# Causal attention: diagonal key blocks of a long and a short group of query tiles in common chunks

## Chip, cores and metric

One Trainium2 chip, one of its cores. The metric is device time in microseconds (us) of one execution. The engines are named as in the profile: PE is the TensorE matmul queue, PEld its weight loads, DVE VectorE, ACT ScalarE, POOL GpSimd, SP the queue that issues the DMAs.

## What is computed

`x` has shape (4, 2048, 256). After a layer norm come a causal attention of 16 heads of 16 columns and a mixture-of-experts feed-forward with LoRA, both added to `x`. The attention, which the change concerns, is

```python
R = |pos_q - pos_k|
R_hat = (1 + exp(v)) / (1 + exp(v - w * R))          # per head
scores = relu(q @ k.T) * R_hat, keys behind the query masked
attn = softmax(scores / sqrt(16)); ctx = attn @ v    # then ctx @ Wo + bo
```

A batch entry and a head make a **unit**: 64 units, each 2048 queries by 2048 keys of which the lower triangle counts.

## The kernel before

Three programs run one after the other: a small table of `R_hat` by distance, the feed-forward with the q, k and v projections, and the attention (`attention`, from L502), which is the second part of the span.

**Tiles and groups.** The 16 query tiles (128 queries each) of a unit form four groups `q` of four tiles `r` (`QUAD` = 4). Tile t = 4q + r needs t + 1 key blocks of 128 keys, so group 3 has 58 blocks, group 0 has 10, group 2 has 42 and group 1 has 26: 136 in a unit. `order` (L545) takes the groups as 3, 0, 2, 1.

**Slots.** Scores are made slot by slot: a slot is one tile and up to 1024 keys; a unit has 24. PE computes a slot's scores (`score`, L862) into one of two pairs of PSUM banks, and may start slot s only when DVE has finished slot s - 2 (`scaled`, L861). DVE multiplies by the decay, takes the row maximum and writes `rows` (`scale`, L800; a small read of the accumulator ends it), and once a tile is complete subtracts the maximum (`less_max`, L809), one slot later. POOL then masks the diagonal block (L734).

**Chunks.** The way back goes chunk by chunk. `transposed(c)` (L865) transposes the chunk's blocks with PE (L877) into one of three PSUM banks, ACT takes the exponential of the bank in one instruction (`exponent`, L743, through the helper of L741), and `output(c)` (L883) multiplies by the values (L892). The stationary operand there is the 32-column `vx`, and block (q, r, k) goes to the 32-partition **strip** `r` of the accumulator bank, columns of group q. So four blocks of different `r` use four different quarters of the array's columns.

**Which blocks make a chunk (L553 to L555).** Key block k of group q is needed by the tiles r with k <= 4q + r. While k <= 4q all four tiles need it, and the chunk has four blocks. The three last key blocks are needed by r = 1, 2, 3, by r = 2, 3, and by r = 3; the last two lists are joined in one chunk:

```python
blocks = [[(k, r) for r in range(QUAD) if k <= t0 + r] for k in range(t0 + QUAD)]
chunks += [(u, q, b) for b in blocks[:-2] + [blocks[-2] + blocks[-1]]]
```

Group q thus has 4q + 1 full chunks, one with strips 1, 2, 3 and one with strips 2, 3, 3: 36 chunks in a unit, 8 of them with three blocks.

**Order on PE (L922 to L947).** For each chunk c: its transposes; then the slots that are due (`slots_after[c]`, L597 to L609: as long as the key blocks made stay within `LEAD` = 76 of those transposed); after every fourth chunk a **batch** of four `output`s, of chunks c - 5 to c - 2 (`batch_after`, L579; 576 batches); and at few places a `folded` (the unit's accumulator transposed back, L900), `ctx_transposed` and `project` (the output projection, L907 and L918). ACT evacuates the accumulator half by half (`accumulated`, L749): groups 3 and 0, then 2 and 1. `folded` on ACT (L757) is one copy of 512 columns.

Of the kernel before, what the change touches and what calls it, by code (L numbers as in the profile page):

```python
# [8 lines left out]
ACT = mybir.ActivationFunctionType  # L9

P = 128
# [490 lines left out]
def attention(nc, q_parts, k_parts, v_dram, y_dram, table, wo, ident, out):  # L502

    ctx = ExitStack()
    with ctx:  # L505
# [36 lines left out]
        inv_done, normed = sem("inv_done"), sem("normed")  # L542
        projected = sem("projected")

        order = [q for i in range(NQ // 2) for q in (NQ - 1 - i, i)]  # L545
        tiles, slots, chunks = [], [], []
        for u in range(NU):
            for q in order:
                for r in range(QUAD):
                    t = QUAD * q + r  # L550
                    slots += [(len(tiles), k, min(SLOT, (t + 1) * P - k)) for k in range(0, (t + 1) * P, SLOT)]
                    tiles.append((u, q, r))
                t0 = QUAD * q  # L553
                blocks = [[(k, r) for r in range(QUAD) if k <= t0 + r] for k in range(t0 + QUAD)]
                chunks += [(u, q, b) for b in blocks[:-2] + [blocks[-2] + blocks[-1]]]  # L555
        NS, NC = len(slots), len(chunks)
        tile_at = {uqr: n for n, uqr in enumerate(tiles)}
        first_slot = [next(s for s, x in enumerate(slots) if tiles[x[0]][0] == u) for u in range(NU)]
        last_slot = first_slot[1:] + [NS]
        last_slot = [s - 1 for s in last_slot]  # L560
        first_chunk = [next(c for c, x in enumerate(chunks) if x[0] == u) for u in range(NU)]
        last_chunk = [c - 1 for c in first_chunk[1:] + [NC]]
        chunk_at = {(u, q, k): c for c, (u, q, blocks) in enumerate(chunks) for k, r in blocks}
        last_of_quad = {(u, q): c for c, (u, q, blocks) in enumerate(chunks)}
        ends_tile = lambda s: s + 1 == NS or slots[s + 1][0] != slots[s][0]
        key_blocks = [0]
        for n, k0, kn in slots:
# [2 lines left out]
        def row_free(s):  # L570
            n, k0, kn = slots[s]
            u, q, r = tiles[n]
            return chunk_at[u - 1, q, (k0 + kn) // P - 1] if u else -1

        freed = [max([-1] + [row_free(x) for x in range(max(0, s - 8), s)]) for s in range(NS)]

# [5 lines left out]
        evac_after, fold_after, ctx_after, proj_after = {}, {}, {}, {}  # L582
        for u in range(NU):
            for half in range(2):
                c = output_at[last_of_quad[u, order[2 * half + 1]]]
                evac_after.setdefault(min(c + LAG_E, NC - 1), []).append((u, half))
            fold_after.setdefault(min(c + LAG_F, NC - 1), []).append(u)
        evacs_before = {c: sum(output_at[last_of_quad[u, order[2 * half + 1]]] < c for u in range(NU) for half in range(2)) for c in batch_after}
# [8 lines left out]
        slots_after, made = {-1: []}, 0  # L597
        while key_blocks[made] <= LEAD:
            slots_after[-1].append(made)
            made += 1  # L600
        made_at = {-1: made}
        t_blocks = 0
        for c in range(NC):
            slots_after[c] = []
            while made < NS and key_blocks[made] <= t_blocks + LEAD and row_free(made - 2) < c:
                slots_after[c].append(made)
                made += 1
            t_blocks += len(chunks[c][2])
            made_at[c] = made  # L609
        assert made == NS  # L610
        norm_before, add_after = {}, {}
# [28 lines left out]
        def bank_of(kind, i):  # L640
            return ps[:, 4 + ring_at[kind, i] % NTB, :]
# [95 lines left out]
        @block.scalar  # L737
        def _(act_e):
            def read(kind, i, dst, src, func, scale=1.0):
                act_e.wait_ge(t_psum, ring_at[kind, i] + 1)  # L740
                nc.scalar.activation(dst, src, func, scale=scale).then_inc(t_read, 1)  # L741

            def exponent(c):  # L743
                m = len(chunks[c][2])
                if c >= NPROB:
                    act_e.wait_ge(pv_done, c - NPROB + 1)
                read("chunk", c, probs[c % NPROB][:, 0:m * P], bank_of("chunk", c)[:, 0:m * P], ACT.Exp, SM_SCALE)

            def accumulated(u, half):  # L749
                q0, q1 = sorted(order[2 * half:2 * half + 2])  # L750
                if u >= 2 and half == 0:
                    act_e.wait_ge(t_psum, ring_at["fold", u - 2] + 1)
                act_e.wait_ge(pv_done, max(batch_after[output_at[last_of_quad[u, order[2 * half + 1]]]]) + 1)
                nc.scalar.activation(o_parts[u % 2][:, q0:q1 + 1:q1 - q0, :], ps[:, ACC, :].rearrange("p (q c) -> p q c", c=P)[:, q0:q1 + 1:q1 - q0, :],
                                     ACT.Copy).then_inc(o_done, 1)

            def folded(u):  # L757
                if u >= 2:
                    act_e.wait_ge(normed, u - 1)
                read("fold", u, o_t[u % 2][:].rearrange("p t c -> p (t c)"), bank_of("fold", u), ACT.Copy)  # L760

            def ctx_in(b, g, d):
                n = b * GB + g
                if n >= 2 and d == 0:
                    act_e.wait_ge(t_psum, ring_at["proj", (n // GB if n % GB >= 2 else b - 1, (n - 2) % GB, 1)] + 1)
# [82 lines left out]
        def _(pe):  # L848
            mm = nc.tensor.matmul
            pe.wait_ge(consts, 2)  # L850

            def score(s, i):
                n, k0, kn = slots[s]
                u, q, r = tiles[n]
                t, k = QUAD * q + r, k0 + i * G
                wd = min(G, kn - i * G)
                if i == 0:
                    if s == first_slot[u]:
                        pe.wait_ge(qk_in[u % 2], 16 * LOADS * (u // 2 + 1))
                    if s >= 2:  # L860
                        pe.wait_ge(scaled, s - 1)  # L861
                ins = mm(ps[:, 2 * (s % 2) + i, 0:wd], qx[u % 2][:, t * P:(t + 1) * P], kx[u % 2][:, k:k + wd], start=True, stop=True)  # L862
                if (i + 1) * G >= kn:
                    ins.then_inc(s_psum, 1)

            def transposed(c):
                u, q, blocks = chunks[c]
                n = tile_at[u, q, QUAD - 1]
                if blocks[0][0] == 0:
                    pe.wait_ge(row_done, n + 1)  # L870
                if blocks[-1][0] >= QUAD * q:
                    pe.wait_ge(diag_done, n + 1)
                wait_for_bank(pe, "chunk", c)
                pieces = [(s, i) for s in slots_after[c] for i in range((slots[s][2] + G - 1) // G)]
                bank = bank_of("chunk", c)
                for i, (k, r) in enumerate(blocks):
                    last = nc.tensor.transpose(bank[:, i * P:(i + 1) * P], rows[q][:, r, k * P:(k + 1) * P], ident[:])  # L877
                    if i + 1 == len(blocks):
                        last.then_inc(t_psum, 1)
                for s, i in pieces:  # L880
                    score(s, i)

            def output(c):  # L883
                u, q, blocks = chunks[c]
                if blocks[0][0] == 0:
                    if c == first_chunk[u]:
                        pe.wait_ge(vx_done, u + 1)
# [3 lines left out]
                for i, (k, r) in enumerate(blocks):  # L891
                    last = mm(ps[r * QW:(r + 1) * QW, ACC, q * P:(q + 1) * P], vx[u % 2][:, k, :], probs[c % NPROB][:, i * P:(i + 1) * P],  # L892
                              start=(k == 0), stop=(k == QUAD * q + r))
                last.then_inc(pv_done, 1)

            def folded(u):
# [25 lines left out]
            for s in slots_after[-1]:  # L922
                for i in range((slots[s][2] + G - 1) // G):
                    score(s, i)
            for c in range(NC):
                transposed(c)
                for k in batch_after.get(c, ()):
                    output(k)
                if c == NC - 1:
# [112 lines left out]
```

## Times and profile before

| | before |
|---|---|
| time, median of 3 runs | 4098.67 us (4098.4 to 4099.44) |
| profiled execution, its own time | 4097.44 us |
| its span, first to last instruction | 4095.7 us |
| mean granted PE clock | 0.993 of full |
| PE busy | 3916.2 us (96%) |
| DVE busy | 2800.9 us (68%) |
| ACT busy | 1690.9 us (41%) |
| POOL busy | 842.9 us (21%) |

The busy shares are means over two parts of the span, the feed-forward up to about 1650 us and the attention behind it, in which the engines are loaded differently. A matmul's end is modelled, and matmuls overlap in the array: what a matmul costs in a stream is read from the distance between starts, not from its duration.

### The profile page before, as it was taken

Reading aid. Unit: us, or ns where it says so; the run is one execution under the profiler, and the core shown is the slowest. Engines: PE = TensorE matmul, PEld = TensorE weight load, DVE = VectorE, ACT = ScalarE, POOL = GpSimd, SP = SyncE. Lnnn points to the kernel's source line nnn. Section 1 sums busy time; section 2 is a strip of 40 time slices with the busy share of each in tenths; the row PEclk is TensorE's granted clock in tenths of the full one; section 3 lists DMA queues with packets and bytes.
Section 4 is the critical chain, followed back from the end, with each engine's and each line's share of the span. In section 5 each row is a group of like instructions: output and inputs, shape, how many; then the busy total and the mean of one; then the engine's idle time right before and its main releaser. Section 6 shows DMA issues by size and latency. Waiting matters only on the chain. (4 is left out here: it accounts for less than half of the span.)

```text
span 4095.7 us, 88280 instructions
## 1 busy us (share of the span) xinstructions
PE 3916.2 (96%) x34048; PEld 2660.4 (65%) x34048; DVE 2800.9 (68%) x5593; ACT 1690.9 (41%) x3217; POOL 842.9 (21%) x1486
## 2 busy tenths in 40 slices
PE   5999999999999999699999999999999999999998
PEld 2555555555555555477777777777777777777777
DVE  3444444444444443499999988889888889888886
ACT  2222222222222221155555555555555555555554
POOL 1333333333333333011111111111111111111110
PEclk9999999999999999799999999999999999999999
DMA  3100100110100000321222212222222223222221
GB/s 97 32 31 31 31 31 31 31 31 31 31 31 31 31 26 26 118 59 52 62 63 63 60 59 71 68 66 80 61 74 70 60 70 84 62 64 64 74 70 36
DMA packets 111171, 221.11 MB, mean 54 GB/s; under 512 B 8160, under 2 KB 85472, under 8 KB 102624
## 3 DMA queue, kind: packets, MB, share of 16 engines
q1 hardware_dynamic: 106672, 210.29, 17.5%
q8 instruction: 245, 4.01, 0.4%
q10 hardware_dynamic: 4144, 5.91, 0.4%
q14 instruction: 110, 0.90, 0.1%
HBM read 165.70 MB, written 50.47 MB: 53 GB/s over the span
## 5 line engine op out<-in xcount | busy, mean ns | idle before, releaser
L741 ACT ACTIVATE probs<-ps_attn 128x512 f32<-128x512 f32 (+1 forms) x2304 | 1244.8, 573 | 1022.3 <-PE ps_attn L877 996.5
L877 PE MATMUL ps_attn<-ident,rows 128*128 128x128 f32 x8704 | 1222.6, 276 | 0.2 <-ACT probs L741 0.2
L877 PEld LDWEIGHTS ps_attn<-ident,rows 128*128 128x128 f32 x8704 | 984.0, 141 | 225.0 <-issue 90.0
L800 DVE CUSTOM_DVE_ANT_0 rows<-ps_attn,factor 128x1024 f32<-128x1024 f32 (+7 forms) x1024 | 1006.2, 983 | 170.1 <-PE ps_attn L862 164.4
L862 PE MATMUL ps_attn<-kx,qx 128*128 128x512 bf16 (+3 forms) x2560 | 714.2, 350 | 125.2 <-DVE row_max L800 94.7
L809 DVE TENSOR_SCALAR rows<-rows,row_max 128x1664 f32<-128x1664 f32 (+15 forms) x1024 | 800.2, 782 | 0.0
L734 POOL TENSOR_SCALAR_AFFINE_SELECT rows<-rows 128x128 f32<-128x128 f32 x1024 | 299.7, 293 | 2033.3 <-DVE rows L809 2033.3
L892 PE MATMUL ps_attn<-probs,vx 128*32 128x128 f32 x17408 | 677.3, 276 | 0.0
L892 PEld LDWEIGHTS ps_attn<-probs,vx 128*32 128x32 f32 x17408 | 522.5, 109 | 174.3 <-issue 173.3
L369 DVE TENSOR_TENSOR act<-ps,silu_w 128x512 f32<-128x512 f32 x256 | 175.1, 689 | 641.1 <-POOL silu_w L185 641.1
L185 POOL TENSOR_TENSOR silu_w<-silu,weightT 128x512 f32<-128x512 f32 x256 | 338.4, 1322 | 1075.6 <-ACT silu L254 1075.6
L800 DVE CUSTOM_DVE_ANT_0 rows<-ps_attn,factor,row_max 128x640 f32<-128x640 f32 (+7 forms) x512 | 416.5, 814 | 89.4 <-PE ps_attn L862 88.5
L254 ACT ACTIVATE silu<-ps 128x512 f32<-128x512 f32 x256 | 152.9, 597 | 649.3 <-PE ps L443 501.2
L862 PEld LDWEIGHTS ps_attn<-kx,qx 128*128 128x128 bf16 x2560 | 235.8, 98 | 208.4 <-DVE row_max L800 160.1
L443 PE MATMUL ps<-loraT,b_sb 128*128 128x512 f32 x512 | 261.4, 592 | 0.0
L442 PE MATMUL ps<-xnT,wg_sb 128*128 128x512 f32 x512 | 242.2, 596 | 5.5 <-DVE b_sb L359 5.5
L447 PE MATMUL ps<-loraT,b_sb 128*128 128x512 f32 x512 | 240.8, 593 | 1.2 <-DVE act L369 1.2
L442 PE MATMUL ps<-xnT,wu_sb 128*128 128x512 f32 x512 | 240.6, 592 | 0.0
L464 PE MATMUL ps<-wd_sb,both 128*128 128x256 f32 x1024 | 231.4, 379 | 0.0
L456 PE MATMUL ps<-act,a_sb 128*128 128x512 f32 x512 | 222.3, 592 | 0.0
L464 PEld LDWEIGHTS ps<-wd_sb,both 128*128 128x128 f32 x1024 | 194.6, 190 | 33.3 <-issue 7.6
L194 POOL TENSOR_TENSOR both<-act 128x512 f32<-128x512 f32 x128 | 184.0, 1443 | 27.5 <-DVE act L369 27.5
(97 smaller groups left out, 2328.5 us busy)
## 6 DMA issues: line engine op xcount, KB each, us to landing
factor<-table SPq DMA_DIRECT2D x64, 1024.0 KB, 19.2
qx<-q_parts SPq DMA_DIRECT2D x64, 384.0 KB
kx<-k_parts SPq DMA_DIRECT2D x128, 192.0 KB
q_parts<-parts SPq DMA_DIRECT2D x96, 128.0 KB
k_parts<-parts SPq DMA_DIRECT2D x96, 128.0 KB
x_sb<-x SPq DMA_DIRECT2D x16, 512.0 KB, 3.9
v_dram<-v_sb SPq DMA_DIRECT2D x16, 512.0 KB, 3.8
y_dram<-y_sb SPq DMA_DIRECT2D x16, 512.0 KB, 2.9
```

Of the source, the lines that this page charges most:

```text
L185: nc.gpsimd.tensor_tensor(silu_w[:, n % 3, :], silu[:, n % 3, :], weightT[i][:, s, :], ALU.mult).then_inc(silu_w_done, 1)
L442: mm(out, w[:, d, cols], xnT[i][:, d, :], start=(d == 0), stop=False)
L443: last = mm(out, b[:, cols], loraT[i][:, 0, a, :], start=False, stop=True)
L447: last = mm(out, b[:, cols], loraT[i][:, 1, a, :], start=False, stop=True, skip_group_check=True)
L464: mm(out, both[:, f, tile], wd_sb[:, f, :], start=(f == 0), stop=False)
L734: nc.gpsimd.affine_select(out=diag, in_=diag, compare_op=ALU.is_ge, fill=MASKED, base=0, pattern=[[-1, P]], channel_multiplier=1).then_inc ...
L741: nc.scalar.activation(dst, src, func, scale=scale).then_inc(t_read, 1)
L800: nc.vector.tensor_tensor_reduce(out=rows[q][:, r, k0:k0 + kn], in0=ps[:, 2 * (s % 2):2 * (s % 2) + 2, :].rearrange("p a b -> p (a b)")[:, ...
L809: nc.vector.tensor_scalar(row, row, 0.0, top[:, s % NTOP:s % NTOP + 1], ALU.max, ALU.subtract).then_inc(row_done, 1)
L862: ins = mm(ps[:, 2 * (s % 2) + i, 0:wd], qx[u % 2][:, t * P:(t + 1) * P], kx[u % 2][:, k:k + wd], start=True, stop=True)
L877: last = nc.tensor.transpose(bank[:, i * P:(i + 1) * P], rows[q][:, r, k * P:(k + 1) * P], ident[:])
L892: last = mm(ps[r * QW:(r + 1) * QW, ACC, q * P:(q + 1) * P], vx[u % 2][:, k, :], probs[c % NPROB][:, i * P:(i + 1) * P], start=(k == 0), s ...
```

## The change

Groups are taken in pairs, (3, 0) and (2, 1). The full chunks of both groups come first; then three chunks hold the diagonal remainders of both. The short group's tile r uses strip 3 - r in place of r. Remainder i of the long group (strips i to 3) is joined with remainder 4 - i of the short one, which then fills the strips i - 1 down to 0. A unit has 34 chunks, all of four blocks, each block in a strip of its own.

Core of the diff:

```diff
-        order = [q for i in range(NQ // 2) for q in (NQ - 1 - i, i)]
+        NH = NQ // 2
+        pairs = [(NQ - 1 - i, i) for i in range(NH)]
+        strip = lambda q, r: r if q >= NH else QUAD - 1 - r
...
-                t0 = QUAD * q
-                blocks = [[(k, r) for r in range(QUAD) if k <= t0 + r] for k in range(t0 + QUAD)]
-                chunks += [(u, q, b) for b in blocks[:-2] + [blocks[-2] + blocks[-1]]]
+                    chunks += [(u, half, [(q, r, k) for r in range(QUAD)]) for k in range(QUAD * q + 1)]
+                chunks += [(u, half, [(q, r, QUAD * q + i) for q, i in zip(pair, (i, QUAD - i)) for r in range(i, QUAD)]) for i in range(1, QUAD)]
...
-            while made < NS and key_blocks[made] <= t_blocks + LEAD and row_free(made - 2) < c:
+            while made < NS and (key_blocks[made] <= progress + LEAD or c == NC - 1) and (made < 2 or row_free(made - 2) <= c):
                 made += 1
...
+            slots_after[c] = next_slots(c, QUAD * (c + 1))
...
-                read("chunk", c, probs[c % NPROB][:, 0:m * P], bank_of("chunk", c)[:, 0:m * P], ACT.Exp, SM_SCALE)
+                read("chunk", c, probs[c % NPROB][:], bank_of("chunk", c), ACT.Exp, SM_SCALE)
...
-                read("fold", u, o_t[u % 2][:].rearrange("p t c -> p (t c)"), bank_of("fold", u), ACT.Copy)
+                nc.scalar.activation(o[:, 0:NH], bank[:, 0:NH, ::-1, :], ACT.Copy)
+                nc.scalar.activation(o[:, NH:NQ], bank[:, NH:NQ], ACT.Copy).then_inc(t_read, 1)
...
-                for i, (k, r) in enumerate(blocks):
-                    last = mm(ps[r * QW:(r + 1) * QW, ACC, q * P:(q + 1) * P], vx[u % 2][:, k, :], probs[c % NPROB][:, i * P:(i + 1) * P],
-                              start=(k == 0), stop=(k == QUAD * q + r))
+                for q, r, k in blocks:
+                    a = strip(q, r)
+                    last = mm(ps[a * QW:(a + 1) * QW, ACC, q * P:(q + 1) * P], vx[u % 2][:, k, :], probs[c % NPROB][:, a * P:(a + 1) * P],
+                              start=(k == 0 and q >= NH), stop=(k == QUAD * q + r), skip_group_check=(q < NH))
```

The pacing of the slots counts the blocks of the current chunk as done (`QUAD * (c + 1)`), where before they counted from the next one on. A mixed chunk waits for the masks of both groups; `row_free`, the tables of the last chunk of a half and the evacuation follow the new lists. The copy out of the fold becomes two of 256 columns, since the short groups' tiles come back in reversed order.

## Rows read from the trace of the kernel before

**Rows 1.** The page: the span.

```profile
span 4095.7 us, 88280 instructions
```

**Rows 2.** Busy time of each engine in a long stretch of the attention.

```profile
core 0: us, PE busy (x) PEld busy (x) DVE busy (x) ACT busy (x) POOL busy (x), PEclk, DMA share, GB/s
1740.00:4000.00 2260.00, 2172.98 (x27938) 1698.99 (x27927) 2022.78 (x4066) 1250.02 (x2408) 307.86 (x1042) 1.00 0.23 66
```

**Rows 3.** Waits in the attention, 1740 to 4000 us: total, times, longest.

```profile
ACT probs L741 <- PE ps_attn L877: 918.3, 882, 2.4
DVE rows L800 <- PE ps_attn L862: 216.4, 367, 1.3
...
PEld ps_attn L862 <- DVE row_max L800: 141.8, 247, 1.0
```

**Rows 4.** Groups by shape: busy, mean of one, idle before, releaser.

```profile
L877 PE MATMUL ps_attn<-ident,rows 128*128 128x128 f32 x8704 | 1222.6, 276 | 0.2 <-ACT probs L741 0.2
L741 ACT ACTIVATE probs<-ps_attn 128x512 f32<-128x512 f32 x1792 | 1018.2, 597 | 692.6 <-PE ps_attn L877 681.6 <-PE ps_attn L892 0.5 <-issue 0.2
...
L892 PE MATMUL ps_attn<-probs,vx 128*32 128x128 f32 x17408 | 677.3, 276 | 0.0
...
L741 ACT ACTIVATE probs<-ps_attn 128x384 f32<-128x384 f32 x512 | 249.9, 489 | 329.7 <-PE ps_attn L877 314.9
...
L754 ACT ACTIVATE o_parts<-ps_attn 128x256 f32<-128x256 f32 x128 | 48.4, 378 | 0.7 <-PE ps_attn L892 0.7
```

**Rows 5.** Timeline of PE in a unit: start, duration, line, count [idle before].

```profile
3490.67 0.49 PE L877 MATMUL ps_attn<-ident,rows 128*128 128x128 f32 x3
3491.71 0.61 PE L862 MATMUL ps_attn<-kx,qx 128*128 128x512 bf16 x2 [0.56 <-DVE row_max L800]
3492.25 1.08 PE L892 MATMUL ps_attn<-probs,vx 128*32 128x128 f32 x32
3493.26 1.31 PE L877 MATMUL ps_attn<-ident,rows 128*128 128x128 f32 x10
3494.41 0.59 PE L862 MATMUL ps_attn<-kx,qx 128*128 128x512 bf16 x2
...
3506.91 1.08 PE L892 MATMUL ps_attn<-probs,vx 128*32 128x128 f32 x30
3507.92 1.09 PE L877 MATMUL ps_attn<-ident,rows 128*128 128x128 f32 x8
...
3509.83 0.60 PE L877 MATMUL ps_attn<-ident,rows 128*128 128x128 f32 x4
3511.20 0.39 PE L862 MATMUL ps_attn<-kx,qx 128*128 128x512 bf16 x1 [0.77 <-DVE row_max L800]
3511.51 1.28 PE L892 MATMUL ps_attn<-probs,vx 128*32 128x128 f32 x30
3512.73 0.55 PE L877 MATMUL ps_attn<-ident,rows 128*128 128x128 f32 x3
...
3514.37 0.61 PE L877 MATMUL ps_attn<-ident,rows 128*128 128x128 f32 x4
3515.15 0.61 PE L862 MATMUL ps_attn<-kx,qx 128*128 128x512 bf16 x2 [0.17 <-DVE row_max L800]
```

**Rows 6.** Timeline of PE up to 3013.84 and up to 3013.90 us.

```profile
3013.38 0.64 PE L892 MATMUL ps_attn<-probs,vx 128*32 128x128 f32 x14
...
3013.38 0.79 PE L892 MATMUL ps_attn<-probs,vx 128*32 128x128 f32 x18
```

**Rows 7.** Timeline of DVE: first slots of two units, then group 0.

```profile
3459.13 1.22 DVE L800 CUSTOM_DVE_ANT_0 rows<-ps_attn,factor 128x1024 f32<-128x1024 f32 x1
...
3495.32 1.22 DVE L800 CUSTOM_DVE_ANT_0 rows<-ps_attn,factor 128x1024 f32<-128x1024 f32 x1
...
3509.51 1.28 DVE L809 TENSOR_SCALAR rows<-rows,row_max 128x2048 f32<-128x2048 f32 x1
3510.71 0.42 DVE L800 CUSTOM_DVE_ANT_0 rows<-ps_attn,factor 128x256 f32<-128x256 f32 x1
```

More of the change, by code:

```diff
@@ L543, in attention @@
         projected = sem("projected")
-        order = [q for i in range(NQ // 2) for q in (NQ - 1 - i, i)]
+        NH = NQ // 2
+        pairs = [(NQ - 1 - i, i) for i in range(NH)]
+        strip = lambda q, r: r if q >= NH else QUAD - 1 - r
         tiles, slots, chunks = [], [], []
         for u in range(NU):
[L548 to L552, printed above, removed]
-                t0 = QUAD * q
-                blocks = [[(k, r) for r in range(QUAD) if k <= t0 + r] for k in range(t0 + QUAD)]
-                chunks += [(u, q, b) for b in blocks[:-2] + [blocks[-2] + blocks[-1]]]
+            for half, pair in enumerate(pairs):
+                for q in pair:
+                    for r in range(QUAD):
+                        t = QUAD * q + r
+                        slots += [(len(tiles), k, min(SLOT, (t + 1) * P - k)) for k in range(0, (t + 1) * P, SLOT)]
+                        tiles.append((u, q, r))
+                    chunks += [(u, half, [(q, r, k) for r in range(QUAD)]) for k in range(QUAD * q + 1)]
+                chunks += [(u, half, [(q, r, QUAD * q + i) for q, i in zip(pair, (i, QUAD - i)) for r in range(i, QUAD)]) for i in range(1, QUAD)]
         NS, NC = len(slots), len(chunks)
+        assert all(sorted(strip(q, r) for q, r, k in blocks) == list(range(QUAD)) for u, half, blocks in chunks)
         tile_at = {uqr: n for n, uqr in enumerate(tiles)}
@@ L562, in attention @@
         last_chunk = [c - 1 for c in first_chunk[1:] + [NC]]
-        chunk_at = {(u, q, k): c for c, (u, q, blocks) in enumerate(chunks) for k, r in blocks}
-        last_of_quad = {(u, q): c for c, (u, q, blocks) in enumerate(chunks)}
+        chunk_at = {(u, *block): c for c, (u, half, blocks) in enumerate(chunks) for block in blocks}
+        last_of_half = {(u, half): c for c, (u, half, blocks) in enumerate(chunks)}
         ends_tile = lambda s: s + 1 == NS or slots[s + 1][0] != slots[s][0]
@@ L572, in row_free @@
             u, q, r = tiles[n]
-            return chunk_at[u - 1, q, (k0 + kn) // P - 1] if u else -1
+            return max(chunk_at[u - 1, q, r, k] for k in range(k0 // P, (k0 + kn) // P)) if u else -1
         freed = [max([-1] + [row_free(x) for x in range(max(0, s - 8), s)]) for s in range(NS)]
@@ L584, in attention @@
             for half in range(2):
-                c = output_at[last_of_quad[u, order[2 * half + 1]]]
+                c = output_at[last_of_half[u, half]]
                 evac_after.setdefault(min(c + LAG_E, NC - 1), []).append((u, half))
             fold_after.setdefault(min(c + LAG_F, NC - 1), []).append(u)
-        evacs_before = {c: sum(output_at[last_of_quad[u, order[2 * half + 1]]] < c for u in range(NU) for half in range(2)) for c in batch_after}
+        evacs_before = {c: sum(output_at[last_of_half[u, half]] < c for u in range(NU) for half in range(2)) for c in batch_after}
         for b in range(B):
@@ L595, in attention, with next_slots @@
                     proj_after.setdefault(min(c + 19 + 8 * half, NC - 1), []).append((b, g, half))
[L597 to L602, printed above, removed]
-        for c in range(NC):
-            slots_after[c] = []
-            while made < NS and key_blocks[made] <= t_blocks + LEAD and row_free(made - 2) < c:
-                slots_after[c].append(made)
-                made += 1
-            t_blocks += len(chunks[c][2])
+        made, made_at = 0, {}
+        def next_slots(c, progress):
+            nonlocal made
+            first = made
+            while made < NS and (key_blocks[made] <= progress + LEAD or c == NC - 1) and (made < 2 or row_free(made - 2) <= c):
+                made += 1
+            return range(first, made)
+        slots_first, slots_after = next_slots(-1, 0), {}
+        for c in range(NC):
+            slots_after[c] = next_slots(c, QUAD * (c + 1))
             made_at[c] = made
@@ L743, in exponent @@
             def exponent(c):
-                m = len(chunks[c][2])
                 if c >= NPROB:
                     act_e.wait_ge(pv_done, c - NPROB + 1)
-                read("chunk", c, probs[c % NPROB][:, 0:m * P], bank_of("chunk", c)[:, 0:m * P], ACT.Exp, SM_SCALE)
+                read("chunk", c, probs[c % NPROB][:], bank_of("chunk", c), ACT.Exp, SM_SCALE)
             def accumulated(u, half):
-                q0, q1 = sorted(order[2 * half:2 * half + 2])
+                q1, q0 = pairs[half]
                 if u >= 2 and half == 0:
                     act_e.wait_ge(t_psum, ring_at["fold", u - 2] + 1)
-                act_e.wait_ge(pv_done, max(batch_after[output_at[last_of_quad[u, order[2 * half + 1]]]]) + 1)
+                act_e.wait_ge(pv_done, max(batch_after[output_at[last_of_half[u, half]]]) + 1)
                 nc.scalar.activation(o_parts[u % 2][:, q0:q1 + 1:q1 - q0, :], ps[:, ACC, :].rearrange("p (q c) -> p q c", c=P)[:, q0:q1 + 1:q1 - q0, :],
@@ L759, in folded @@
                     act_e.wait_ge(normed, u - 1)
-                read("fold", u, o_t[u % 2][:].rearrange("p t c -> p (t c)"), bank_of("fold", u), ACT.Copy)
+                act_e.wait_ge(t_psum, ring_at["fold", u] + 1)
+                o, bank = o_t[u % 2][:].rearrange("p (q r) c -> p q r c", r=QUAD), bank_of("fold", u).rearrange("p (q r c) -> p q r c", r=QUAD, c=QW)
+                nc.scalar.activation(o[:, 0:NH], bank[:, 0:NH, ::-1, :], ACT.Copy)
+                nc.scalar.activation(o[:, NH:NQ], bank[:, NH:NQ], ACT.Copy).then_inc(t_read, 1)
             def ctx_in(b, g, d):
@@ L850, in _, with scores @@
             pe.wait_ge(consts, 2)
-            def score(s, i):
+            def scores(s):
                 n, k0, kn = slots[s]
                 u, q, r = tiles[n]
[L855 to L864, printed above, removed]
@@ L866, in transposed @@
-            def transposed(c):
[L867 to L872, printed above, removed]
-                wait_for_bank(pe, "chunk", c)
-                pieces = [(s, i) for s in slots_after[c] for i in range((slots[s][2] + G - 1) // G)]
-                bank = bank_of("chunk", c)
-                for i, (k, r) in enumerate(blocks):
[L877 to L881, printed above, removed]
+                if s == first_slot[u]:
+                    pe.wait_ge(qk_in[u % 2], 16 * LOADS * (u // 2 + 1))
@@ new lines, in scores @@
+                if s >= 2:
+                    pe.wait_ge(scaled, s - 1)
+                at = (QUAD * q + r) * P
+                for i, k in enumerate(range(k0, k0 + kn, G)):
+                    wd = min(G, k0 + kn - k)
+                    last = mm(ps[:, 2 * (s % 2) + i, 0:wd], qx[u % 2][:, at:at + P], kx[u % 2][:, k:k + wd], start=True, stop=True)
+                last.then_inc(s_psum, 1)
+            def transposed(c):
+                u, half, blocks = chunks[c]
+                for q in sorted({q for q, r, k in blocks}):
+                    n = tile_at[u, q, QUAD - 1]
+                    if blocks[0][2] == 0:
+                        pe.wait_ge(row_done, n + 1)
+                    if blocks[-1][2] >= QUAD * q:
+                        pe.wait_ge(diag_done, n + 1)
+                wait_for_bank(pe, "chunk", c)
+                for q, r, k in blocks:
+                    at = strip(q, r) * P
+                    last = nc.tensor.transpose(bank_of("chunk", c)[:, at:at + P], rows[q][:, r, k * P:(k + 1) * P], ident[:])
+                last.then_inc(t_psum, 1)
@@ L883, in output @@
             def output(c):
[L884 to L887, printed above, removed]
+                u, half, blocks = chunks[c]
+                if c == first_chunk[u]:
+                    pe.wait_ge(vx_done, u + 1)
                 if c == min(batch_after[output_at[c]]) and evacs_before[output_at[c]]:
@@ L890, in output @@
                 pe.wait_ge(t_read, read_count["chunk", c])
-                for i, (k, r) in enumerate(blocks):
-                    last = mm(ps[r * QW:(r + 1) * QW, ACC, q * P:(q + 1) * P], vx[u % 2][:, k, :], probs[c % NPROB][:, i * P:(i + 1) * P],
-                              start=(k == 0), stop=(k == QUAD * q + r))
+                for q, r, k in blocks:
+                    a = strip(q, r)
+                    last = mm(ps[a * QW:(a + 1) * QW, ACC, q * P:(q + 1) * P], vx[u % 2][:, k, :], probs[c % NPROB][:, a * P:(a + 1) * P],
+                              start=(k == 0 and q >= NH), stop=(k == QUAD * q + r), skip_group_check=(q < NH))
                 last.then_inc(pv_done, 1)
@@ L920, in project @@
                 last.then_inc(t_psum, 1)
-            for s in slots_after[-1]:
-                for i in range((slots[s][2] + G - 1) // G):
-                    score(s, i)
+            for s in slots_first:
+                scores(s)
             for c in range(NC):
                 transposed(c)
+                for s in slots_after[c]:
+                    scores(s)
                 for k in batch_after.get(c, ()):
```

## The prediction

> **What bounds the kernel now.** I read the page first: the span of 4095.7 us [rows 1] has two parts, and only the attention is changed. The stretch view of the attention comes next: of 2260 us PE is busy 2173 (96%) and DVE 2023 (90%), ACT half, POOL a seventh [rows 2]. So PE sets the pace, and DVE is close behind: whatever is taken from PE soon meets DVE. The waits say the same from both sides [rows 3]: ACT waits for PE's transposes 918 us, which costs nothing; DVE waits for PE's scores 216 us; and PE's score loads wait for DVE 142 us. The last is real loss, because PE is the bound.
>
> The timeline of one unit shows how both lie. The first slots of two units without an output projection are 3495.32 - 3459.13 = 36.19 us apart [rows 7]. In it PE runs without a gap but at a few slots, read by distances of starts, with a transpose at 0.11 us: three transposes take 3491.71 - 3490.67 = 1.04 instead of 0.33 us, a stall of 0.71; four take 3511.20 - 3509.83 = 1.37 instead of 0.44, a stall of 0.93; four take 3515.15 - 3514.37 = 0.78, a stall of 0.34 [rows 5]. With about 0.2 in two smaller ones that is **2.2 us of stall a unit**, so PE's own work is 34.0 us. (The bracketed idle times are smaller, since a modelled end hides part of the gap.) DVE's own work in such a unit is at least 0.895 x 36.19 = 32.4 us [rows 2, 7].
>
> **What a block costs in a batch.** A batch of 32 matmuls (16 blocks, two passes each) takes 3493.26 - 3492.25 = 1.01 us; one of 30 (15 blocks: three full chunks and strips 1, 2, 3) takes 3507.92 - 3506.91 = 1.01 too; but another of 30 (strips 2, 3, 3 and three full chunks) takes 3512.73 - 3511.51 = 1.22 [rows 5]. Not the number of blocks counts but the fullest strip: four blocks in strip 3 give 1.01, five give 1.22, so a block holds its strip for 0.21 to 0.22 us while the other strips run beside it. Per batch, some 0.14 us (1.01 - 4 x 0.218) come on top, and around it the scores before it last 3492.25 - 3491.71 = 0.54 instead of about 0.43 us and the ten transposes behind it 1.15 instead of 1.09 [rows 5]: 0.31 us a batch in all.
>
> **The change part by part.**
> - *Strips.* Before, strip 3 has the most blocks: 16 + 4 + 12 + 8 = 40 a unit. After, all strips have 34. Six blocks less on the longest strip, 6 x 0.218 = 1.31 us a unit, **-84 us** in 64 units. All of it lies on PE, the engine that bounds.
> - *Batches.* 2304 chunks become 2176, so 576 batches become 544: 32 x 0.31 = **-10 us**.
> - *Transposes and scores.* 8704 transposes and 17408 output matmuls [rows 4] before and after; the slots and their matmuls too. Nothing.
> - *ACT.* 1792 exponentials at 597 ns and 512 at 489 ns [rows 4] are 1268 us; 2176 at 597 are 1299. The fold's copy as two of 256 columns (378 ns each by the evacuation's row [rows 4]) costs 2 x 378 - 597 = 0.16 us a unit, 10 us. 41 us more on an engine that is busy 55% and waits for PE 918 us [rows 2, 3]. Nothing, but for 0.2 us at the last fold, which is on the tail.
> - *Strip order.* A short group's blocks come in strip order 3, 2, 1, 0, right behind a chunk that ended with strip 3. Whether PE can go on with other strips while one is taken decides the price. It can: in the batch that begins at 3013.38 the first 14 starts are a full chunk and strips 1, 2, 3; the next chunk has strips 2, 3, 3, so only two strips are free for it, yet 18 have started 0.06 us later [rows 6]. The two extra ones can only be strips 0 and 1 of the chunk behind. So the order costs at most the skew of four starts, some 0.02 us at a reversal, below 0.1 us a unit: 0 to +6 us. I take 0, the row being of this same loop.
> - *New waits.* A mixed chunk waits for the masks of the short group too; its first full chunk waited for them already. The long group's remainders are transposed one to two chunks later than before, and its rows are rewritten only some six chunks behind that. Neither ends last. No DMA moves.
> - *Stalls.* Slots come due at a steady 4 blocks a chunk. Counting chunks, group 0's four small slots now fall due as two and two behind neighbouring chunks (before one, two, one behind three), so the fourth stands one chunk, 0.44 us, earlier; the 0.34 stall goes, because the slot behind has one more chunk. DVE's part there is fixed: 1.20 us for subtracting the long row's maximum (3510.71 - 3509.51), then the small tile [rows 7]. With 34 chunks the batch falls differently in odd and even units, while before 36 kept it in place. Walking the slots of two such units, each PE step at its distance and each DVE step at its own, I get stalls of 2.1 us where the batch lies ahead of the small slots (0.75 and 1.15 at two of them, 0.2 at another) and 1.0 us where it lies among them, as it then gives DVE the time. The large stall of 0.71 in group 1 goes, because the slots ahead of it come due a chunk earlier, so DVE no longer sits idle before them. Mean 1.55 against 2.2: -0.65 a unit, -42 us. Units with a projection in them (half of them) stall less today, so I take two thirds: **-28 us**. The ends: all stalls gone, -141; DVE gives back what PE gains, +94. I take the value near the walk, since the same walk over the unit of before gives its 0.93 and its 0.71 to within 0.15.
>
> **Sum.** -84 - 10 - 28 = -122 us on the profiled execution's own 4097.4 us: 3975.4. The median of the runs shown is 1.2 us above that execution: **3976.6, say 3977 us**. A unit would then take 36.19 - 1.46 - 0.45 = 34.3 us, with DVE 94% busy.
>
> **Rivals.**
> 1. *DVE becomes the bound.* PE's own work falls to 34.0 - 1.46 = 32.5 us a unit, DVE's is at least 32.4 [rows 2, 7]. Two engines so equal, coupled by two slots only, can't both be full; the stalls could grow by 0.8 us a unit instead of falling, taking back 51 of the 94: 4098 - 43 = 4055. For it: DVE's work comes unevenly (group 0 needs 3.8 us for ten blocks by the timeline's steps, where the mean block has 0.24). Against: today's DVE idles 216 us in the same units, often right before the places where PE stalls. 0.14.
> 2. *A waiting strip holds up the others.* If a block can't pass one that waits for its strip, blocks start 0.055 us apart and every return to a strip that is not yet free is paid. Before, a group's remainders pay 0.05 + 0.11 + 0.16 = 0.32 us, 0.65 for a pair of groups; after, the reversals of a pair pay 0.16 + 0.11 + 0.05 + 0.05 + 0.16 = 0.54. The gain shrinks to 0.11 x 128 = 14 us and the batches' 10: 4075. The batch of 1.22 speaks against it: by this rule it would take 15 x 0.055 + 0.16 + 0.14 = 1.12, and rows 6 show the passing itself. 0.04. The Trainium skill has such a rule ("TensorE: Matmul & The Clock Gate", section "Step-by-step: what each phase is for"): only weight loads are pulled ahead, matmuls stay in program order. The trace disagrees as far as different strips go.
> 3. *Slower.* The place is group 0: if DVE arrives there late, as it does when PE needs less time for the chunks ahead, PE waits at the second and the fourth small slot in full. The walk has DVE 0.5 to 0.8 us behind at that point; each further 1 us of lag is 1 us of stall in each unit. Today's stalls there are 1.1 us. They would have to reach 2.6 to cancel the gain; at 3.1 the time is 4098 + 32 = 4130. Since a stall also lets DVE catch up, the lag doesn't add up from unit to unit. 0.05.
>
> That the change does not do what it says I can exclude nearly: the chunk lists can be counted (34, four strips each), and the rows give the strip its price. What remains, 0.77, is the forecast, with its own range of 3940 to 4015.
>
> **Range and chances.** A difference of under 0.2% (8 us) can't be told from none here. The range runs from 3940 (stalls down to 0.9 us a unit, -84, with the -94 would be 3920; I leave out the lowest part, since DVE would then be 98% busy) up to 4040, which takes in the upper end of the strip order and of stalls that stay or grow by half a microsecond a unit. Left out are most of rival 1 and rivals 2 and 3. Faster by over 0.2%: 0.93 (forecast, rival 2, nearly all of rival 1); within: 0.03; slower: 0.04.
>
> **What would show it.** In the profile after: batches all at x32 and 1.01 us, none at 1.22; 2176 exponentials, all of 512 columns; PE's busy share about the same and DVE's up to 94% of the attention; the wait of PE's score loads for DVE at 142 us or below in the same stretch; a unit at about 34.3 us, alternating between two patterns. Batches longer than 1.01 us would mean that the strip order costs; score waits far above 142 us, that DVE took the gain. The step I trust least is the stalls.

## The result, and the profile after

The changed kernel takes 3971.33 us (3970.75 to 3971.9, 4 runs) against 4098.83 us: a ratio of 0.9687, 95% interval 0.9672 to 0.9703, **127.5 us less**. Forecast were 3977 us and a range of 3940 to 4040.

The page of the changed kernel: span, busy time, and the groups that answer to those of [rows 4].

```profile
span 3969.8 us, 87075 instructions
...
PE 3773.3 (95%) x33541; PEld 2584.0 (65%) x34048; DVE 2789.2 (70%) x5593; ACT 1678.7 (42%) x3153; POOL 846.0 (21%) x1486
...
L742 ACT ACTIVATE probs<-ps_attn 128x512 f32<-128x512 f32 x2176 | 1224.2, 597 | 877.9 <-PE ps_attn L879 858.3
L879 PE MATMUL ps_attn<-ident,rows 128*128 128x128 f32 x8704 | 1226.5, 276 | 38.9 <-POOL rows L735 37.6
...
L865 PE MATMUL ps_attn<-kx,qx 128*128 128x512 bf16 (+3 forms) x2053 | 600.2, 342 | 103.6 <-DVE row_max L803 48.0
...
L891 PE MATMUL ps_attn<-probs,vx 128*32 128x128 f32 x17408 | 588.2, 276 | 0.2
```

The same transposes and the same output matmuls as in [rows 4], and 2176 exponentials, all of 512 columns. What has changed is L891: the time in which one of these matmuls runs fell from 677.3 to 588.2 us with their number unchanged, so more of them run beside each other.

The L865 group has only 2053 of its 2560 matmuls: this trace misses some score matmuls, and the wait that ended at such a one shows as another's (the 37.6 us behind POOL at L879 are waits for DVE at a slot whose matmul is missing: in the run with ascending strips below, whose time is the same and whose 2560 score matmuls are all there, L879 has 0.0 us of idle time). The weight loads are complete, so from here on I read PE's stalls by them.

PE in two units that follow each other, around the small slots of group 0:

```profile
3411.91 1.04 PE L879 MATMUL ps_attn<-ident,rows 128*128 128x128 f32 x8
3412.78 0.22 PE L865 MATMUL ps_attn<-kx,qx 128*128 128x128 bf16 x1
3413.84 0.28 PE L865 MATMUL ps_attn<-kx,qx 128*128 128x256 bf16 x1 [0.84 <-DVE row_max L803]
3414.05 1.08 PE L891 MATMUL ps_attn<-probs,vx 128*32 128x128 f32 x32
3415.07 0.66 PE L879 MATMUL ps_attn<-ident,rows 128*128 128x128 f32 x4
```

and the weight loads of score slots that waited for DVE, in the same two units (the last number is the idle time before):

```profile
3413.84 0.10 PEld L865 LDWEIGHTS ps_attn<-kx,qx 128*128 128x128 bf16 x1 [1.06 <-DVE row_max L803]
...
3416.54 0.11 PEld L865 LDWEIGHTS ps_attn<-kx,qx 128*128 128x128 bf16 x2 [0.24 <-DVE row_max L803]
...
3421.43 0.11 PEld L865 LDWEIGHTS ps_attn<-kx,qx 128*128 128x128 bf16 x2 [0.62 <-DVE row_max L803]
...
3448.08 0.10 PEld L865 LDWEIGHTS ps_attn<-kx,qx 128*128 128x128 bf16 x1 [0.49 <-DVE row_max L803]
...
3449.83 0.10 PEld L865 LDWEIGHTS ps_attn<-kx,qx 128*128 128x128 bf16 x1 [1.19 <-DVE row_max L803]
```

The first three lines are of one unit, the last two of the next. The two have different stalls: where the batch lies behind the second small slot, that slot waits 1.06 us; where it lies behind the long slot after them, the second and the fourth wait 0.49 and 1.19 us. Every batch takes 1.01 us (3415.07 - 3414.05; the starts shown are rounded), those with mixed chunks too. Over the whole attention the starts give 543 batches at 1.01 us and one longer at the end, 551 us in all; before they were 320 at 1.01 and 255 at 1.22 or 1.23, and one longer, 638 us. The first slots of neighbouring plain units are 33.69 and 34.73 us apart on DVE (medians), 34.21 on the mean, where there were 36.19 [rows 7].

Busy time from 1740 to 3900 us, after:

```profile
1740.00:3900.00 2160.00, 2055.72 (x27723) 1641.19 (x28219) 2031.47 (x4106) 1251.58 (x2373) 313.20 (x1052) 1.00 0.24 69
```

DVE is now busy 2031.5 of 2160 us, 94% [rows 2: 90%]. The waits in the same stretch, of the kernel before and of the changed one:

```profile
DVE rows L800 <- PE ps_attn L862: 207.2, 351, 1.3
...
PEld ps_attn L862 <- DVE row_max L800: 135.5, 236, 1.0
```

```profile
PEld ps_attn L865 <- DVE row_max L803: 110.4, 168, 1.4
DVE rows L803 <- PE ps_attn L865: 105.8, 270, 0.8
```

Both fell. To add the stalls up I took, for each of the 1536 slots, the distance of its first weight load from the load before, less the distance that stands there without a wait (0.11 us behind a transpose): **178 us before, 138 after**. This sum counts some 0.1 us a stall more than starts of matmuls do, in all kernels alike. Of the 127.5 us, 39 are thus shorter stalls, and the rest, 88, PE's own work: 87 in the batches themselves, and about 1 around the 32 batches that are gone.

### The profile page after: what moved, and what is told of

It is laid out like the page before. It is cut to its first block and busy times, and to the rows that moved or that the text cites. A ratio compares the mean times of both kernels' runs of the same rounds, so it can differ in the third digit from the quotient of the medians.

```text
span 3969.8 us, 87075 instructions
## 1 busy us (share of the span) xinstructions
PE 3773.3 (95%) x33541; PEld 2584.0 (65%) x34048; DVE 2789.2 (70%) x5593; ACT 1678.7 (42%) x3153; POOL 846.0 (21%) x1486
## 5 line engine op out<-in xcount | busy, mean ns | idle before, releaser
L742 ACT ACTIVATE probs<-ps_attn 128x512 f32<-128x512 f32 x2176 | 1224.2, 597 | 877.9 <-PE ps_attn L879 858.3
L879 PE MATMUL ps_attn<-ident,rows 128*128 128x128 f32 x8704 | 1226.5, 276 | 38.9 <-POOL rows L735 37.6
L879 PEld LDWEIGHTS ps_attn<-ident,rows 128*128 128x128 f32 x8704 | 989.2, 141 | 229.0 <-issue 66.9
L865 PE MATMUL ps_attn<-kx,qx 128*128 128x512 bf16 (+3 forms) x2053 | 600.2, 342 | 103.6 <-DVE row_max L803 48.0
L891 PE MATMUL ps_attn<-probs,vx 128*32 128x128 f32 x17408 | 588.2, 276 | 0.2
L891 PEld LDWEIGHTS ps_attn<-probs,vx 128*32 128x32 f32 x17408 | 441.9, 109 | 152.7 <-issue 148.7
L865 PEld LDWEIGHTS ps_attn<-kx,qx 128*128 128x128 bf16 x2560 | 237.1, 98 | 174.8 <-DVE row_max L803 128.6
```

The lines of the kernel that those rows point to most:

```text
L865: last = mm(ps[:, 2 * (s % 2) + i, 0:wd], qx[u % 2][:, at:at + P], kx[u % 2][:, k:k + wd], start=True, stop=True)
L879: last = nc.tensor.transpose(bank_of("chunk", c)[:, at:at + P], rows[q][:, r, k * P:(k + 1) * P], ident[:])
L891: last = mm(ps[a * QW:(a + 1) * QW, ACC, q * P:(q + 1) * P], vx[u % 2][:, k, :], probs[c % NPROB][:, a * P:(a + 1) * P], start=(k == 0 and ...
```

## The experiments

Each is timed in rounds with the kernel before (4099.1 to 4099.3 us in these comparisons). Ratios are against it, with their 95% interval.

**Uneven strips, all else as changed.**

```diff
-        strip = lambda q, r: r if q >= NH else QUAD - 1 - r
+        strip = lambda q, r: r
...
-                for q, r, k in blocks:
+                for i, (q, r, k) in enumerate(blocks):
                     a = strip(q, r)
```

(with the blocks at position i of the bank, and the fold's copy not reversed)

> The changed kernel, but the short groups keep strip r: the same 34 chunks, the same batches and the same pacing, only the strips are uneven again (a mixed chunk has two blocks in strip 3, six more a unit). Theory (the fullest strip of a batch sets its length): 6 x 0.218 us x 64 = 84 us come back, less what shorter stalls give: 4030 to 4056 us, batches with mixed chunks at 1.2 to 1.7 us. Rival (the gain is from fewer, fuller chunks and from the pacing): 3971 to 3985 us.

Measured: 4049.84 us, ratio 0.988 (0.9863 to 0.9896), 78.5 us above the changed kernel. Its batches on PE's timeline:

```profile
3401.08 1.08 PE L890 MATMUL ps_attn<-probs,vx 128*32 128x128 f32 x32
3402.09 0.66 PE L878 MATMUL ps_attn<-ident,rows 128*128 128x128 f32 x4
...
3405.04 1.30 PE L890 MATMUL ps_attn<-probs,vx 128*32 128x128 f32 x32
3406.27 0.66 PE L878 MATMUL ps_attn<-ident,rows 128*128 128x128 f32 x4
...
3425.51 1.73 PE L890 MATMUL ps_attn<-probs,vx 128*32 128x128 f32 x32
3427.17 0.66 PE L878 MATMUL ps_attn<-ident,rows 128*128 128x128 f32 x4
```

All have 32 matmuls, and they take 1.01, 1.23 and 1.66 us: four, five and seven blocks in strip 3, at 0.218 each and 0.14 on top (64 others, not shown, with six blocks, take 1.44 or 1.45). Over the attention the batches sum to 633 us, 82 above the changed kernel's 551, in as many batches; the stalls differ by 5. So the strips are the cause, not the number of chunks. What this run keeps over the kernel before, 49 us, is about what the new pacing alone gives (below).

**Reversed strips in the kernel before.** 36 chunks as they were, the short groups in strip 3 - r.

```diff
+                    a = r if q >= NQ // 2 else QUAD - 1 - r
-                    last = mm(ps[r * QW:(r + 1) * QW, ACC, q * P:(q + 1) * P], vx[u % 2][:, k, :], probs[c % NPROB][:, i * P:(i + 1) * P],
+                    last = mm(ps[a * QW:(a + 1) * QW, ACC, q * P:(q + 1) * P], vx[u % 2][:, k, :], probs[c % NPROB][:, i * P:(i + 1) * P],
```

> The kernel before with its 36 chunks, but the short groups in strip 3 - r: over a unit every strip now holds 34 blocks, while within each batch that has a remainder one strip still holds five. Theory (the balance counts within a batch, since PE goes on to other work between batches): no gain, 4095 to 4103 us, the same batches at 1.22 us. Rival (balance over the unit is enough): 84 us less, about 4015.

Measured: 4098.35 us, ratio 0.9998 (0.9989 to 1.0008). The batches sum to 638 us and the stalls to 178, both as before. The strips are even over the unit and nothing is gained: the balance must be within a batch. This run also has the fold's copy in two, which costs nothing that can be measured.

**The new pacing alone, in the kernel before.**

```diff
             slots_after[c] = []
-            while made < NS and key_blocks[made] <= t_blocks + LEAD and row_free(made - 2) < c:
-                slots_after[c].append(made)
-                made += 1
             t_blocks += len(chunks[c][2])
+            while made < NS and key_blocks[made] <= t_blocks + LEAD and row_free(made - 2) <= c:
+                slots_after[c].append(made)
+                made += 1
```

> The kernel before, but the slots come due one chunk earlier, as in the changed kernel (the blocks of the current chunk count). PE's own work is the same. Theory: only stalls move, by at most 0.4 us a unit: 4073 to 4125 us. Rival (the pacing is a main part of the gain): 4060 us or less.

Measured: 4051.76 us, ratio 0.9885 (0.9869 to 0.9902), **47.3 us less**, more than I gave it: the rival's number. The stalls fall from 178 to 130 us, which is the whole gain. Waiting score loads over about a unit's length, before and with the pacing (x2 is the two loads of a long slot, or, where it lasts 0.31 us, two small slots):

```profile
3478.95 0.11 PEld L862 LDWEIGHTS ps_attn<-kx,qx 128*128 128x128 bf16 x2 [0.41 <-DVE row_max L800]
...
3491.71 0.11 PEld L862 LDWEIGHTS ps_attn<-kx,qx 128*128 128x128 bf16 x2 [0.79 <-DVE row_max L800]
...
3509.44 0.31 PEld L862 LDWEIGHTS ps_attn<-kx,qx 128*128 128x128 bf16 x2 [0.17 <-DVE row_max L800]
...
3511.19 0.10 PEld L862 LDWEIGHTS ps_attn<-kx,qx 128*128 128x128 bf16 x1 [1.00 <-DVE row_max L800]
```

```profile
3401.24 0.31 PEld L862 LDWEIGHTS ps_attn<-kx,qx 128*128 128x128 bf16 x2 [0.28 <-DVE row_max L800]
...
3403.00 0.10 PEld L862 LDWEIGHTS ps_attn<-kx,qx 128*128 128x128 bf16 x1 [1.00 <-DVE row_max L800]
...
3411.46 0.11 PEld L862 LDWEIGHTS ps_attn<-kx,qx 128*128 128x128 bf16 x2 [0.20 <-DVE row_max L800]
```

The waits of 0.41 (group 2's second tile) and 0.79 (group 1's last) are gone, and a short one of 0.20 has come; those of group 0 stay, as their slots stand where they stood.

**The lead one chunk shorter and longer, in the changed kernel.**

```diff
-        LEAD = 76
+        LEAD = 72        # and 80, 84 in two others
```

> The changed kernel with LEAD 72 in place of 76, which takes the earlier due times back (one chunk later). Theory: PE's own work is the same, stalls move by at most 0.4 us a unit: 3946 to 3997 us. Rival (the earlier due times carry the fall of the stalls, 39 us): 4010 us.

> The changed kernel with LEAD 80: slots come due one chunk earlier still. From 72 to 76 the stalls fell by 54 us, in group 1 and at the first slots of group 2. Theory (a slot due earlier gives DVE work before it would idle, until only the small slots' stalls are left, which are fixed by DVE's steps there): little more to gain, 3955 to 3975 us. Rival (each chunk of lead is worth the same): about 3925 us.

> The changed kernel with LEAD 84, two chunks earlier than 76. Theory as for 80: 3950 to 3985 us, since only the alignment of slots to batches changes. Rival (each chunk of lead is worth the same): about 3880 us.

| LEAD | time, us | ratio | stalls by weight loads, us |
|---|---|---|---|
| 72 | 4019.47 | 0.9805 (0.9789 to 0.9822) | 192 |
| 76 | 3971.33 | 0.9687 (0.9672 to 0.9703) | 138 |
| 80 | 4003.1 | 0.9767 (0.975 to 0.9783) | 173 |
| 84 | 3978.47 | 0.9704 (0.9688 to 0.972) | 143 |

With 72 the rival was right again: the pacing is worth 48 us here too. But at 80 both were wrong, and 84 came out in the theory's range. More lead is neither a steady gain nor nothing: the time goes up by 32 and down again, and follows the stalls (differences of 54, 35 and 5 us in the stalls, 48, 32 and 7 in the time). With 72 the group-1 stall is back, 0.68 us in every second unit:

```profile
3414.80 0.10 PEld L865 LDWEIGHTS ps_attn<-kx,qx 128*128 128x128 bf16 x1 [0.82 <-DVE row_max L803]
...
3416.55 0.10 PEld L865 LDWEIGHTS ps_attn<-kx,qx 128*128 128x128 bf16 x1 [1.19 <-DVE row_max L803]
...
3432.95 0.11 PEld L865 LDWEIGHTS ps_attn<-kx,qx 128*128 128x128 bf16 x2 [0.68 <-DVE row_max L803]
```

With 80 the fourth small slot waits 1.20 us in both kinds of unit:

```profile
3405.06 0.10 PEld L865 LDWEIGHTS ps_attn<-kx,qx 128*128 128x128 bf16 x1 [1.20 <-DVE row_max L803]
...
3439.44 0.10 PEld L865 LDWEIGHTS ps_attn<-kx,qx 128*128 128x128 bf16 x1 [1.20 <-DVE row_max L803]
```

With 76 and with 84 it does so in every second unit only; in the others the batch lies behind the second small slot, which waits 1.06 us, and the fourth waits hardly at all. So what counts is which chunk a slot stands behind and where the batches lie, not how far ahead the scores are.

**Ascending strips.** The outputs of a chunk sorted by strip.

```diff
-                for q, r, k in blocks:
+                for q, r, k in sorted(blocks, key=lambda x: strip(x[0], x[1])):
                     a = strip(q, r)
```

> The changed kernel, but each chunk's output blocks are issued in ascending strip order, so that strip 3 never stands right behind strip 3. Theory (PE goes on with the other strips while one is taken): the order costs only a skew of some 0.02 us at a reversal, 0 to 6 us in all: 3965 to 3973 us. Rival (a waiting strip holds up the others): 0.54 us less a pair of groups, up to 69 us: 3902 to 3930 us.

Measured: 3971.34 us, ratio 0.9687 (0.9671 to 0.9703), the changed kernel's time (to 0.01 us, where the runs of one kernel spread over 1.2 to 1.4). The order 3, 2, 1, 0 costs nothing; the prediction's second rival is out.

**Strip by strip.** All blocks of a batch in strip 0, then in strip 1, and so on; `pv_done` rises by four at the end.

```diff
+                for a in range(QUAD):
+                    for c in ks:
+                        u, half, blocks = chunks[c]
+                        for q, r, k in blocks:
+                            if strip(q, r) == a:
+                                last = mm(ps[a * QW:(a + 1) * QW, ACC, q * P:(q + 1) * P], ...)
```

> The changed kernel, but a whole batch is issued strip by strip: the four blocks of strip 0, then the four of strip 1, and so on (and its chunks are released together). It asks how far PE passes a waiting strip. If without a limit, the batch stays at about 1.01 us and the kernel at 3971 to 3985 us. If not at all, a batch takes 16 x 0.218 = 3.5 us, 544 x 2.5 us = 1360 us more. If a few instructions far: between, batches of 2 to 3.3 us, 4500 to 5200 us. I expect the last.

Measured: 4712.8 us, ratio 1.1497 (1.1477 to 1.1516). A batch takes 2.39 us: not 1.01, and not 32 x 0.109 = 3.49, which is what 32 matmuls one after the other would take. A batch and what follows it; then the same batch cut off at 3404.90 and at 3404.95 us:

```profile
3404.46 2.46 PE L894 MATMUL ps_attn<-probs,vx 128*32 128x128 f32 x32
3406.85 1.09 PE L879 MATMUL ps_attn<-ident,rows 128*128 128x128 f32 x8
```

```profile
3404.46 0.62 PE L894 MATMUL ps_attn<-probs,vx 128*32 128x128 f32 x4
...
3404.46 0.76 PE L894 MATMUL ps_attn<-probs,vx 128*32 128x128 f32 x6
```

Up to 3404.90 us four have started, one every 0.11 us, all in strip 0. Then two start 0.006 us apart, and one strip can't take two at that distance: the second is the first of strip 1, which passes three that still wait for strip 0. So PE passes a taken strip, but only some three or four matmuls far.

**DVE with less to do, before and after.** The subtraction is done on the first 128 columns of a row only and the exponential's scale is 1e-6; the rest of each row's subtraction is left out.

```diff
-                nc.vector.tensor_scalar(row, row, 0.0, top[:, s % NTOP:s % NTOP + 1], ALU.max, ALU.subtract).then_inc(row_done, 1)
+                nc.vector.tensor_scalar(row[:, 0:P], row[:, 0:P], 0.0, top[:, s % NTOP:s % NTOP + 1], ALU.max, ALU.subtract).then_inc(row_done, 1)
```

> The kernel before, but DVE subtracts the row maximum only from the first 128 columns of a row, and the exponential's scale is 1e-6 (left out: the subtraction on the rest of each row). DVE has some 500 us less to do, so PE should hardly stall, and the time is PE's own work: 4099 less most of the 135 to 177 us of stall, 3925 to 3965 us.

> The changed kernel with the same part left out. Theory: against the same edit of the kernel before, the strips and batches show alone, 94 us by the prediction's two terms: 3830 to 3870 us, 89 to 99 us below it. If part of those terms was wrongly priced, the difference is smaller, 80 us as at equal pacing.

Measured: 3997.93 us before (ratio 0.9753, 0.9737 to 0.9769) and 3926.3 us changed (0.958, 0.9564 to 0.9595). Both expectations missed: the two are 72 us apart, not 89 to 99, and though DVE is busy only 74% of the changed kernel's stretch, 70 us of stall are left before and 93 in the changed kernel. Busy time, and the slots that still wait, of the changed kernel with this edit:

```profile
1740.00:3900.00 2160.00, 2091.00 (x28297) 1673.73 (x28794) 1597.09 (x4151) 1274.38 (x2422) 314.04 (x1064) 1.00 0.25 69
```

```profile
3412.85 0.10 PEld L865 LDWEIGHTS ps_attn<-kx,qx 128*128 128x128 bf16 x1 [0.44 <-DVE row_max L803]
...
3451.16 0.11 PEld L865 LDWEIGHTS ps_attn<-kx,qx 128*128 128x128 bf16 x2 [0.24 <-DVE row_max L803]
...
3456.06 0.11 PEld L865 LDWEIGHTS ps_attn<-kx,qx 128*128 128x128 bf16 x2 [0.62 <-DVE row_max L803]
```

The 0.62 is the same as in the changed kernel: this slot, the third tile of group 2, must wait until DVE has scaled the slot two before it, for which the scores have only just come. DVE's side of it:

```profile
3454.77 1.23 DVE L803 CUSTOM_DVE_ANT_0 rows<-ps_attn,factor 128x1024 f32<-128x1024 f32 x1 [1.02 <-PE ps_attn L865]
```

DVE itself stood idle for 1.02 us before this slot, and PE's next load starts at 3456.06, when the 1.23 us are over. Such a stall comes from the two pairs of banks, the place of the slots and the length of one scaling; less subtraction doesn't remove it. Whether a faster scaling would, no run shows. Time less stalls is 3928 and 3834 us, 94 apart, so PE's own saving is 88 to 94 us by the two pairs.

**Subtractions held back around the small slots.** Behind small slots 1 and 2 DVE doesn't subtract; it makes up for it behind the third (late) or the fourth (later).

```diff
+            held = []
             for s in range(NS):
...
                 if s and ends_tile(s - 1):
-                    less_max(s - 1)
+                    held.append(s - 1)
+                if s % 24 not in (8, 9):        # later: (8, 9, 10)
+                    while held:
+                        less_max(held.pop(0))
```

> The changed kernel, but around a unit's four small slots DVE scales first and subtracts later: the subtractions due behind small slots 1 and 2 follow behind the third, in the old order. Theory (the stalls at small slots 2 and 4 come from the 1.20 us of subtraction that stands behind the first one): those stalls, 1.66 us in one unit and 1.1 to 1.4 in the other, fall to some 0.3, DVE's own work is then the bound at 33.0 to 33.4 us a unit: 3890 to 3935 us. Rival (DVE is full already, a stall only moves): 3960 to 3975 us.

> As the late subtraction, but held back behind the fourth small slot. All four small slots pass without a stall; the four subtractions in a row then stand before the next long slot, for which PE has three chunks of time. Theory: within 15 us of the late subtraction. Rival as there.

Measured: 3997.13 us (0.975, 0.9734 to 0.9766) and 3993.79 us (0.9743, 0.9726 to 0.9759): 26 and 22 us **slower** than the changed kernel. Neither theory gave a loss. The late variant's waits in two units:

```profile
3400.06 0.10 PEld L869 LDWEIGHTS ps_attn<-kx,qx 128*128 128x128 bf16 x1 [0.49 <-DVE row_max L803]
3400.87 0.10 PEld L869 LDWEIGHTS ps_attn<-kx,qx 128*128 128x128 bf16 x1 [0.25 <-DVE row_max L803]
3405.35 0.11 PEld L869 LDWEIGHTS ps_attn<-kx,qx 128*128 128x128 bf16 x2 [0.84 <-DVE row_max L803]
...
3434.14 0.10 PEld L869 LDWEIGHTS ps_attn<-kx,qx 128*128 128x128 bf16 x1 [1.07 <-DVE row_max L803]
...
3439.11 0.10 PEld L869 LDWEIGHTS ps_attn<-kx,qx 128*128 128x128 bf16 x1 [1.02 <-DVE row_max L803]
3442.69 0.11 PEld L869 LDWEIGHTS ps_attn<-kx,qx 128*128 128x128 bf16 x2 [0.62 <-DVE row_max L803]
```

The fourth small slot now waits 0.25 in place of 1.19 us; the second waits as before, since DVE is still at the long slot ahead of it. And the held subtractions stand before group 2's first slots, which wait 0.84 and 1.02 us more, after PE has gone on at full pace. The stall came back later, and larger: 167 us in all.

Of the kernels that do the whole work none beats the changed one; the ascending order equals it.

## Why the prediction was right

**Strips (-84) and batches (-10).** Right, by the rule that the fullest strip sets a batch's length. PE's own saving, forecast at 94 us, is 88 by time less stalls, and 94 in the pair with less work on DVE. All batches but the last stand at 1.01 us, and uneven strips alone bring back 78.5 us. The reversed strips in the old chunks show the rule's second half, that balance counts within the batch.

**Transposes, ACT, new waits: nothing.** Right: 877.9 us of idle time on ACT are left in the exponentials' row, and the split fold costs nothing that can be measured.

**Strip order: 0.** Right, to 0.01 us. The Trainium skill has matmuls stay in program order ("TensorE: Matmul & The Clock Gate", section "Step-by-step: what each phase is for"). The trace disagrees for matmuls in different strips: in the run strip by strip one starts ahead of three that wait.

**Stalls (-28).** The sign is right, the size 11 us too small: -39, where the walk had given -42 and I took two thirds, because units with a projection stall less. The trace gives no reason for that cut. First slots of neighbouring units on DVE (medians): a plain unit went from 36.19 to 34.21 us, and three in a row around a projection from 112.37 to 106.43 together (mean of the two kinds of unit): both are 1.98 us a unit less.

The walk's mean is near for a reason that is partly luck. Where the batch lies ahead of the small slots it gave 2.1 us; the second and the fourth small slot wait 0.49 and 1.19 us for its 0.75 and 1.15, and such a unit stalls 2.1 us by weight loads. Where the batch lies among them it gave 1.0; the trace has 1.06, 0.24 and 0.62, 2.0 us in all, the last two in group 2, where the prediction names no wait after the change. Less some 0.1 for each stall, the two kinds of unit have about 1.7 us each: the walk was some 0.4 too high in the one and some 0.7 too low in the other.

What it gave as one fall are two parts, and I had not split them. The pacing alone takes 47 us out of the kernel before; at equal pacing the new chunks take 80.4 us (4051.76 - 3971.33): 88 of PE's own work, of which 8 go back into stalls (130 to 138). So more than a third of the gain comes from one line of bookkeeping that has nothing to do with strips. The prediction named the mechanism (group 1's large stall goes because the slots ahead come due a chunk earlier), but gave it no price of its own, and my expectation for the pacing alone was too small.

**The sum** gave 5.5 us too little, -122 against -127.5: the stalls 11 too small, the strips and batches up to 6 too large. The two errors have opposite signs, so the total is nearer than its terms.

**The rivals.** DVE as the bound: not here, at 94% busy. That 8 us went back into stalls at equal pacing is no sign of it either, as far as the runs go: with a fifth less work on DVE the changed kernel still has 23 us more of stall than the one before with the same edit (93 against 70). The place of the slots can explain such a growth; a full DVE can't. The slower case has its place right (the small slots of group 0, now up to 1.7 us in one unit) and its price too high.

## What to carry to other kernels

Where small matmuls share the array by column strips, count the blocks of each strip within each batch: the fullest strip is the batch's time, whatever the sum over the kernel says. Where two engines pass work through two buffers, the place of each hand-over in the other engine's queue can be worth two per cent of a stage (here 47 of about 2400 us); vary it by one step both ways, since the effect is not monotonic, and look for a stall that is pushed away by reordering at the next hand-over, where it came back here.

## What was not expected of the hardware and the schedule

PE passes matmuls whose strip is taken, but only three or four far: with 16 blocks in strip order a batch takes 2.39 us instead of 1.01, where without passing it would take 3.49. A DVE with a fifth less to do (1597 in place of 2031 us busy in the stretch) leaves 93 of 138 us of stall: most of the wait for DVE does not come from its subtractions. And the lead of 80 costs 32 us over 76 and 25 over 84, though no slot is due later than at 76; the traces show the fourth small slot's wait in every unit there. I did not try leads between, so whether a finer step would beat 76 stays open.
